# Two batch loops of an attention and expert kernel written out on every engine

## The chip, the cores and the metric

The kernel runs on one core of one Trainium2 chip. The metric is the device time of one launch in microseconds (us), lower is better. Before the change the median of three runs is 1208.37 us.

## The reference, cut to what matters

Eight images of 224x224 are cut into 1024 patches of 7x7 each, embedded into 256 features, and joined with 77 text tokens: S = 1101 tokens for each of 8 batches. One layer of attention with a single head follows, then an expert layer that picks two of eight experts for each batch.

```python
h = concatenate([patches @ W.T + b + pos, txt], axis=1)        # (8, 1101, 256)
n = layernorm(h)
q, k, v = n @ Wq.T + bq, n @ Wk.T + bk, n @ Wv.T + bv
prob = softmax(mask(q @ k.T / 16))                             # 1101 x 1101 per batch
h = h + (prob @ v) @ Wo.T + bo
x = layernorm(h)
route = softmax(softmax(mean(x, tokens) @ Wr + br) * scale)    # one row per batch
top_w, top_i = top_k(route, 2)
y = sum over the two experts of  w * (gelu(x @ W1[e] + b1[e]) @ W2[e] + b2[e])
h = h + layer_norm(y + x) * gamma + beta
```

All of it is in float32. On the matrix engine a float32 factor is split into a high and a low part, and three products stand for one.

## The kernel before, in words

Each engine has a program of its own, and counting semaphores tie them together. There are no barriers: an engine waits for a counter of another to reach a value, and the order of the work on each engine is written out by hand.

Tokens go in tiles of 128 rows. A batch has NT = 9 tiles, in NC = 3 chunks (c) of TC = 3 tiles (j); the last tile has 77 rows. t = b*9 + c*3 + j counts tiles over all batches, and most waits are for such a count plus one.

**Attention.** `batches(eng, body)` (L280) drives this stage on PE, DVE, ACT and POOL: a hardware loop over batches 0 to 6, each with three chunks, and after it batch 7, whose body leaves out the preparation of a next batch (`has_next` False). While batch b is attended, batch b+1 is embedded, normalised and turned. PE's order for a chunk (L1323 to L1376): transposes of the exponentials of tile 0 (`turn_probs`, L1155 by the line of the helper), scores of tile 1 (L1215), three embeddings of the next batch (`embed`, L1220, fed from the tile `pst`), the product with V of tile 0 (`attend`, L1286), and so on for the other tiles. The rest of the work on a tile runs beside it: DVE takes the maximum of the scores (L846) and its shift (L848, L850), ACT the exponentials (L586), ACT the high part of the transposes (PT_hi, L622), DVE the low part (PT_lo, L913). After `attend`, DVE's `finish` adds the result to Z (L873) and takes moments (L876, L878), POOL's `ln2` turns them into a scale and a shift (ve L467, rs L469, nm L472), and ACT's `normal2` makes the normalised tile x2t (L595), which POOL adds to acc (L485). In the last chunk of a batch ACT runs `normal2` for the tile c=2, j=2 at the very end of its body, and the first thing of its next body is `stage_patches` (L557), which writes `pst` for the embeddings that PE is to do next.

**Experts.** `pairs(eng, body)` (L298) drives the second stage on SP, PE, DVE, ACT and POOL: a hardware loop over batches 0, 2 and 4 with two batches in its body (p = 0, 1, which picks the weight buffers), and after it batches 6 and 7. For each of three chunks PE runs eight steps f of a first product (six matmuls, L1215) and a second product (nine matmuls, L1422), two steps of the first ahead of the second; ACT makes the gelu twice (L701, L702) and DVE the low part (L995). SP loads the weights of the next batch (`load_experts`) and stores the output.

In a loop, b is a register: semaphore values such as `NC * t + u + 1` and addresses such as `v_at(V, b, t, r)` (the half of V for b % 2) are worked out by register instructions of the engine's sequencer each time (in the trace FUSED_REGOPS, ALU_OP, MOVE; the loop's end is COMPARE_BRANCH, under the lines of the loops, L283 and L301). Outside the loops they are constants. Two lines depend on which it is, `if type(used) is not int or used > 0` (L811) and `if type(b) is not int or b` (L977), and both leave out only a wait for zero.

Of the kernel before, what the change touches and what calls it, by code (L numbers as in the profile page):

```python
# [27 lines left out]
NB = 8  # L28
# [13 lines left out]
NC = NT // TC  # L42
# [18 lines left out]
def build(nc, x, txt, Wt, bt, pos, Wq, bq, Wk, bk, Wv, bv, Wo, bo, Wr, br, W1, b1, W2, b2, gamma, beta, out):  # L61
    with ExitStack() as ctx:
# [217 lines left out]
        def batches(eng, body):  # L280


            with eng.Fori(0, NB - 1) as b:  # L283
                for c in range(NC):
                    body(b, c, True)
            for c in range(NC):
                body(NB - 1, c, False)

        def width(c):
            return LASTW if c == NC - 1 else CW  # L290
# [7 lines left out]
        def pairs(eng, body):  # L298


            with eng.Fori(0, NB - 2, 2) as b:  # L301
                for p in range(2):
                    for c in range(NC):
                        body(b + p, c, p, True)
            for p in range(2):
                for c in range(NC):
                    body(NB - 2 + p, c, p, p == 0)

        def after(b, c, p, has_next, n):

# [52 lines left out]
        def _(sp):  # L363
# [45 lines left out]
            def store(b, c, p, has_next):  # L409
# [5 lines left out]
                for j in range(TC):  # L415
# [3 lines left out]
                                 z_at(t + j, r)).then_inc(stored[j], 16)  # L419

            pairs(sp, store)
            for j in range(TC):
                sp.wait_ge(stored[j], 16 * NB * NC)
# [3 lines left out]
        def _(pool):  # L427
# [64 lines left out]
            def body(b, c, has_next):  # L492
# [9 lines left out]
                if c == NC - 1:  # L502
                    add_acc(b, c, 2)

            batches(pool, body)


# [20 lines left out]
            def ffn(b, c, p, has_next):  # L528
# [5 lines left out]
                for j in range(TC):  # L534
# [5 lines left out]
                                       ).then_inc(rs3_done, 1)  # L540

            pairs(pool, ffn)


        @block.scalar
        def _(act):
# [66 lines left out]
            def body(b, c, has_next):  # L613
# [5 lines left out]
                for j in range(TC):  # L619
# [23 lines left out]
                    if j == 2:  # L643
# [4 lines left out]
                        if c == NC - 1:  # L648
                            normal2(b, c, 2)

            batches(act, body)

            def split_w1(b, p, k):
# [38 lines left out]
            def ffn(b, c, p, has_next):  # L692
# [5 lines left out]
                for f in range(NF):  # L698
# [13 lines left out]
                    if has_next and c == 2 and f in (3, 5):  # L712
                        split_w2(b + 1, 1 - p, (f - 3) // 2)

            pairs(act, ffn)


        @block.vector
        def _(dve):
# [185 lines left out]
            def body(b, c, has_next):  # L905
                t = b * NT + c * TC
                more = has_next or c < NC - 1
                for j in range(TC):
# [30 lines left out]
                    if j == 2:  # L939
# [7 lines left out]
                        finish(b, c, 2)  # L947

            batches(dve, body)


# [515 lines left out]
```

## Time and profile before

| what | value |
|---|---|
| runs | 1208.37, 1205.63, 1208.82 us (median 1208.37) |
| profiled execution | 1206.29 us, its span 1204.5 us |
| mean granted TensorE clock | 0.971 of full speed |
| PE busy | 1135.6 us, 94% of the span |
| DVE, ACT, POOL busy | 869.8, 611.3, 444.4 us |
| instructions | 26797 |
| HBM | 23.83 MB read, 9.02 MB written |

The profiled execution is one run of its own, 2.08 us below the median of the three others. PE is the matrix engine, PEld its weight loads, which run beside the matmuls; a q behind an engine's name stands for its sequencer, which handles waits, registers and branches and is not counted as busy. A wait row tells who waited, for whom, for how long in total, how many times and the longest. "issue" is time for which the profile shows no other engine to blame.

### The profile page before, as it was taken

What the parts mean: (1) busy time and instruction counts of PE and PEld (TensorE: products, weight loads), DVE (VectorE), ACT (ScalarE), POOL (GpSimd) and SP (SyncE); (2) the same over time, 40 slices, a digit from 0 to 9 for tenths busy, and PEclk for the clock granted to TensorE, in tenths of its full rate; (3) what the DMA queues carried; (4) which work ended last, traced back from release to release, by engine and by line L of the source; (5) the groups of instructions that cost most, each with busy time, mean ns of one, the idle gap of its engine ahead of it and who ended that gap; (6) DMA issues with size and microseconds to landing.
All of it is one profiled execution on the core that took longest, in us unless ns stands there. A gap on an engine that the chain in (4) does not pass through costs nothing.

```text
span 1204.5 us, 26797 instructions
## 1 busy us (share of the span) xinstructions
PE 1135.6 (94%) x8062; PEld 1100.2 (91%) x8062; DVE 869.8 (72%) x2312; ACT 611.3 (51%) x1245; POOL 444.4 (37%) x864
## 2 busy tenths in 40 slices
PE   6789999999999999999999998299999999999997
PEld 5689999999999899899999998299999999999997
DVE  4857777777777787778777654358768776877875
ACT  2334444444444444444444433366767676676763
POOL 3313333333333333333333222044444445444453
PEclk9699999999999999999999998599999999999999
DMA  5000000000000000000000000230303303031201
GB/s 155 1 1 1 2 1 0 0 1 0 1 1 0 1 1 0 1 0 0 1 0 0 1 1 5 83 93 15 105 28 101 94 29 100 19 104 42 87 16 38
DMA packets 38875, 34.04 MB, mean 28 GB/s; under 512 B 12195, under 2 KB 34419, under 8 KB 38771
## 3 DMA queue, kind: packets, MB, share of 16 engines
q1 hardware_dynamic: 38771, 32.86, 8.9%
q8 instruction: 41, 0.67, 0.2%
q14 instruction: 63, 0.52, 0.1%
HBM read 23.83 MB, written 9.02 MB: 27 GB/s over the span
## 4 chain that ended last, share of the span: by engine, by line
PE 84%; DVE 6%; issue 4%; DMA 2%; ACT 1%; POOL 1%; SPq 1%; ACTq 0%; DVEq 0%; POOLq 0%
PE ps L1215 38%; PE ps L1286 18%; PE ps L1422 17%; PE ps L1155 7%; PE ps L1220 2%; DVE PT_lo L913 1%; DVE smax L846 1%; DMA posb<-in_L_tok_pos 1%; DMA w_raw<-in_L_ffn_W 1%; DVE vf L814 1%; DVE Z L873 1%; PE ps L1310 1%; ACT PT_hi L622 1%; DVE st L876 1%; POOL rs L469 0%
## 5 line engine op out<-in xcount | busy, mean ns | idle before, releaser
L1286 PE MATMUL ps<-V_hi,PT_hi 128*128 (+5 forms) x648 | 187.1, 289 | 1.5 <-DVE PT_lo L913 1.5
L995 DVE TENSOR_TENSOR h_lo<-gel,h_hi 128x384 fp32r<-128x384 f32 (+1 forms) x192 | 125.4, 653 | 86.8 <-ACT gel L702 81.8
L1286 PE MATMUL ps<-V_lo,PT_hi 128*128 (+5 forms) x648 | 185.1, 286 | 0.0
L1286 PE MATMUL ps<-V_hi,PT_lo 128*128 (+5 forms) x648 | 185.0, 285 | 0.0
L586 ACT ACTIVATE probs<-ps,smax 128x1101 f32<-128x1101 f32 (+1 forms) x72 | 85.0, 1181 | 168.9 <-DVE smax L850 168.9
L701 ACT ACTIVATE h_hi<-ps,b_cur 128x384 fp32r<-128x384 f32 (+1 forms) x192 | 109.2, 569 | 113.7 <-PE ps L1215 104.4
L1422 PE MATMUL ps<-w_hi,h_hi 128*128 128x256 f32 (+1 forms) x576 | 162.1, 281 | 2.4 <-DVE h_lo L995 2.4
L1422 PE MATMUL ps<-w_hi,h_lo 128*128 128x256 f32 (+1 forms) x576 | 162.0, 281 | 0.0
L1422 PE MATMUL ps<-w_lo,h_hi 128*128 128x256 f32 (+1 forms) x576 | 161.5, 280 | 0.0
L1215 PE MATMUL ps<-xT_hi,G_hi 128*128 (+3 forms) x432 | 149.2, 345 | 1.3 <-DVE G_lo L835 1.3
L1215 PE MATMUL ps<-xf_hi,w_hi 128*128 128x384 f32 (+1 forms) x384 | 131.7, 343 | 15.5 <-DVE w_lo L955 12.1
L1215 PE MATMUL ps<-xT_lo,G_hi 128*128 (+3 forms) x432 | 143.0, 331 | 0.0
L1215 PE MATMUL ps<-xT_hi,G_lo 128*128 (+3 forms) x432 | 142.8, 331 | 0.0
L913 DVE TENSOR_TENSOR PT_lo<-ps,PT_hi 128x384 fp32r<-128x384 f32 x216 | 107.0, 550 | 33.3 <-ACT PT_hi L622 30.5
L1286 PEld LDWEIGHTS ps<-V_hi,PT_hi 128*128 128x128 f32 (+3 forms) x648 | 122.4, 189 | 8.7 <-issue 8.7
L1215 PE MATMUL ps<-xf_lo,w_hi 128*128 128x384 f32 (+1 forms) x384 | 127.7, 332 | 0.0
L1215 PE MATMUL ps<-xf_hi,w_lo 128*128 128x384 f32 (+1 forms) x384 | 127.4, 332 | 0.0
L1286 PEld LDWEIGHTS ps<-V_hi,PT_lo 128*128 128x128 f32 (+3 forms) x648 | 122.7, 189 | 0.0
L1286 PEld LDWEIGHTS ps<-V_lo,PT_hi 128*128 128x128 f32 (+3 forms) x648 | 122.4, 189 | 0.0
L467 POOL TENSOR_SCALAR ve<-mv 128x1 f32<-128x1 f32 (+1 forms) x72 | 16.0, 222 | 276.4 <-DVE mv L878 276.4
L846 DVE TENSOR_REDUCE smax<-ps 128x1 f32<-128x1101 f32 (+1 forms) x72 | 93.4, 1298 | 23.9 <-PE ps L1215 23.9
L1422 PEld LDWEIGHTS ps<-w_hi,h_hi 128*128 128x128 f32 (+1 forms) x576 | 105.7, 184 | 2.7 <-issue 2.7
(177 smaller groups left out, 2906.0 us busy)
## 6 DMA issues: line engine op xcount, KB each, us to landing
w_raw<-in_L_ffn_W SPq DMA_DIRECT2D x32, 512.0 KB, 5.5
out<-Z SPq DMA_DIRECT2D x64, 128.0 KB, 1.7
b_raw<-in_L_ffn_b SPq DMA_DIRECT2D x16, 128.0 KB, 4.6
img<-in_x SPq DMA_DIRECT2D x2, 784.0 KB, 5.3
posb<-in_L_tok_pos SPq DMA_DIRECT2D x1, 1024.0 KB, 9.2
Z<-in_txt SPq DMA_DIRECT2D x1, 616.0 KB
out<-Z SPq DMA_DIRECT2D x8, 77.0 KB
wq_sb<-in_L_attn_Wq SPq DMA_DIRECT2D x1, 256.0 KB, 6.3
```

What stands on the lines that cost most here:

```text
L467: pool.tensor_scalar(ve2[0:r, j:j + 1], mv2[0:r, j, 1:2], EPS, None, ALU.add).then_inc(ve2_done, 1)
L586: act.activation(probs[0:r, 0:S].rearrange("p (a b) -> p a b", b=SW), scores[0:r], ACT.Exp, bias=smax[0:r, j, 2:3], scale=SCALE, accum_out ...
L622: act.activation(PT_hi[:, TC * u:TC * (u + 1), :].rearrange("p a b -> p (a b)"), ps[:, TB[u], 0:CW], ACT.Copy).then_inc(t_hi, 1)
L701: act.activation(h_hi[:, f % NH, 0:w], ps[:, f % 4, 0:w], ACT.Gelu, bias=b1_cur[:, f:f + 1])
L846: dve.reduce_max(smax[0:r, j, 0:1], scores[0:r], AX_XY).then_inc(max_done, 1)
L913: dve.tensor_tensor(PT_lo[:, s, :].rearrange("p a b -> p (a b)"), ps[:, TB[u], 0:CW], PT_hi[:, s, :].rearrange("p a b -> p (a b)").bitcast ...
L995: dve.tensor_tensor(h_lo[:, f % NH, 0:w], gel[:, f % NH, 0:w], h_hi[:, f % NH, 0:w].bitcast(F32), ALU.subtract).then_inc(h_lod, 1)
L1155: return pe.transpose(dst[:, 0:rows], src[0:rows], ident[0:rows, 0:rows])
L1215: m = pe.matmul(dst, lhs[a][h], rhs[r][h], start=(n == 0), stop=(n == 3 * DH - 1))
L1220: m = pe.matmul(ps[:, bank, 0:D], pst[:, j * P:(j + 1) * P], wtT[:], start=True, stop=True)
L1286: m = pe.matmul(ps[0:r, OB, 0:D], PT[0:kr, kt, 0:r], v_at(V, b, kt, kr), start=(n == 0), stop=(n == 3 * NT - 1))
L1422: ins = pe.matmul(ps[0:r, Y0 + j, 0:D], H[:, f % NH, j * P:j * P + r], w_at(W, p, k)[:, q * D:(q + 1) * D], start=(f == 0 and i == 0), sto ...
```

## The change: both loops become Python loops

`batches` and `pairs` call the same bodies in the same order, with b a number from 0 to 7. No instruction of an engine's datapath is added, removed or moved, and the arguments p and has_next are the same for every batch. The hardware loop, its branch and its registers go; every wait and address of batches 0 to 6 (and 0 to 5 of the experts) becomes a constant; each engine's program holds the bodies eight times.

```diff
         def batches(eng, body):
-            with eng.Fori(0, NB - 1) as b:
+            for b in range(NB):
                 for c in range(NC):
-                    body(b, c, True)
-            for c in range(NC):
-                body(NB - 1, c, False)
+                    body(b, c, b < NB - 1)
...
         def pairs(eng, body):
-            with eng.Fori(0, NB - 2, 2) as b:
-                for p in range(2):
-                    for c in range(NC):
-                        body(b + p, c, p, True)
-            for p in range(2):
+            for b in range(NB):
                 for c in range(NC):
-                    body(NB - 2 + p, c, p, p == 0)
+                    body(b, c, b % 2, b < NB - 1)
```

## Rows read from the trace of the kernel before

**Rows 1.** The page: busy time of the engines, and PE's granted clock in 40 slices.
```profile
PE 1135.6 (94%) x8062; PEld 1100.2 (91%) x8062; DVE 869.8 (72%) x2312; ACT 611.3 (51%) x1245; POOL 444.4 (37%) x864
...
PEclk9699999999999999999999998599999999999999
```

**Rows 2.** Waits of PE in the attention loop, 70 to 740 us: total, times, longest.
```profile
PE ps L1220 <- ACT pst L557: 5.3, 6, 1.0
PE ps L1220 <- DVE PT_lo L913: 1.6, 6, 0.3
PE ps L1286 <- DVE PT_lo L913: 1.5, 1, 1.5
PE ps L1155 <- ACT probs L586: 0.4, 1, 0.4
```

**Rows 3.** Waits of PE in the expert stage, 781 us to the end.
```profile
PE ps L1215 <- issue: 3.4, 2, 1.8
```

**Rows 4.** Sequencer instructions of the expert loop, L301: ns min/median/max, first and last start.
```profile
L301 PEldq COMPARE_BRANCH  x3: 83/4004/4120, 881.9 to 1093.2; - x3
...
L301 ACTq COMPARE_BRANCH  x3: 40/45/50, 879.2 to 1090.5; - x3
```

**Rows 5.** The same for the attention loop, L283.
```profile
L283 PEldq COMPARE_BRANCH  x7: 76/208/254, 152.1 to 672.2; - x7
...
L283 DVEq COMPARE_BRANCH  x7: 55/63/63, 156.1 to 676.2; - x7
```

**Rows 6.** Chain, expert batch 0 to 1 (no branch between): start, length, what.
```profile
828.30 1.10 PE ps L1215 x6
...
838.95 0.33 PE ps L1155 x3
```

**Rows 7.** Chain, the same steps from batch 1 to 2 (across the branch).
```profile
880.16 1.09 PE ps L1215 x6
...
884.43 1.65 issue
...
892.69 0.33 PE ps L1155 x3
```

**Rows 8.** DVE's timeline at an attention edge; in brackets idle time before and releaser.
```profile
159.02 0.16 DVE L857 RECIPROCAL smax<-smax 128x1 f32<-128x1 f32 x1 [2.83 <-issue]
```

**Rows 9.** POOL's and ACT's timelines at the same edge, batch 0 to 1.
```profile
157.47 0.26 POOL L472 TENSOR_SCALAR nm<-mv,rs 77x1 f32<-77x1 f32 x1 [0.21 <-POOL rs L469]
...
157.95 0.60 ACT L595 ACTIVATE x2t<-Z,nm,rs 77x256 f32 x1 [3.56 <-POOL nm L472]
158.57 0.52 ACT L557 ACTIVATE pst<-Z 49x384 f32 x1
```

**Rows 10.** The same two hops at the end of batch 7, behind the loop.
```profile
751.13 0.26 POOL L472 TENSOR_SCALAR nm<-mv,rs 77x1 f32<-77x1 f32 x1 [0.51 <-POOL rs L469]
...
751.54 0.60 ACT L595 ACTIVATE x2t<-Z,nm,rs 77x256 f32<-77x256 f32 x1 [8.30 <-POOL nm L472]
```

**Rows 11.** Timeline, in the loop: last matmul of `attend`, then DVE's `finish`.
```profile
144.89 0.28 PE L1286 MATMUL ps<-V_hi,PT_lo 77*128 x1
...
145.43 0.48 DVE L873 SCALAR_TENSOR_TENSOR Z<-ps,smax,Z 128x256 f32 x1 [0.84 <-PE ps L1286]
```

**Rows 12.** The same in batch 7, behind the loop.
```profile
692.95 0.28 PE L1286 MATMUL ps<-V_hi,PT_lo 77*128 77x256 f32 x1
...
693.37 0.48 DVE L873 SCALAR_TENSOR_TENSOR Z<-ps,smax,Z 128x256 f32<-128x256 f32 x1 [2.10 <-PE ps L1286]
```

**Rows 13.** Chain: transposes behind an ordinary tile, and behind the first tile of batch 1.
```profile
98.14 0.98 PE ps L1155 x9
...
164.70 1.11 PE ps L1155 x9
```

**Rows 14.** Windows of 27 `attend` matmuls at two edges: length, busy, then PEclk (1.00 full).
```profile
247.40:252.10 4.70, 4.70 (x27) 4.70 (x27) 0.64 0.01 2
161.20:164.40 3.20, 3.20 (x26) 3.20 (x27) 1.00 0.01 3
```

## The prediction

> **What bounds the kernel now.** I read the page first. PE is busy 94% of the span, DVE 72%, ACT 51%, POOL 37% [rows 1]: an edit that only spares DVE, ACT or POOL work pays nothing unless PE waits for that work. So the second view is the list of PE's waits in each stage. In some 670 us of attention it has only four entries [rows 2], and the reader is to see their counts: 6, 6, 1 and 1. PE is held up once per change of batch, seven times in all, for 5.3 + 1.6 + 1.5 + 0.4 = 8.8 us. In the expert stage the loop's entry is "issue", twice, 3.4 us [rows 3]. Everything else that a register costs lies beside PE's matmuls. The third view is the loops' own lines. The branch of the expert loop holds PE's sequencer for 4.00 and 4.12 us; its third pass, which falls through, takes 0.08 [rows 4]. The branch of the attention loop takes PE only 0.21 [rows 5], while PE still has matmuls queued. DVE's branch itself is short there [rows 5], but its next work starts only after 2.83 us of "issue" [rows 8].
>
> **The change part by part.** Counts and datapath work stay; what goes is branches, register instructions and the time before the first instruction behind a branch.
>
> *Expert loop, PE.* Two taken branches. The step without a branch, batch 0 to 1, runs from 828.30 to 838.95, 10.65 us [rows 6]; the same matmuls across the branch run from 880.16 to 892.69, 12.53 us [rows 7]. The branch costs 1.88 us and not 4.00, because PE works through its queue for the first half: it idles 1.65 [rows 7] and restarts slower by the other 0.23. The second stall idles 3.4 - 1.65 = 1.75 [rows 3, 7], with the same 0.23 it costs 1.98. Together **3.86 us**. What is late next at that place? In rows 6 nothing is, with the same body before and behind it, so all of it should come back. The other engines' branches here (ACT 0.05 [rows 4], and DVE, POOL and SP) lie behind PE's queue and I cost them at nothing: if one of them lagged, PE would idle for it near the branch, and the idle time there is "issue" alone [rows 7].
>
> A published figure is against this term. The Trainium skill, "Advanced Engine Details and Errata", section Control Flow Timing, gives a compare-and-branch as about 108 ns. By it the two branches would be worth about 0.2 us and the sum would shrink by 3.6 us; the trace agrees on ACT and DVE at best in order of size (0.045 and 0.063 us [rows 4, 5]) and differs on PE, where the measured 4.00 decides.
>
> *Attention edges.* The stall at an edge is not the branch itself. Its chain is: `attend` of tile c=2, j=1 ends on PE, DVE's `finish`, `value_sum`, ACT's V_hi, DVE's maximum and shift, ACT's exponentials, V_hi again, DVE's V_lo, `finish` of the last tile, POOL's ve, rs, nm, ACT's x2t, pst, and only then PE's `embed`. x2t of the last tile waits 3.56 us for POOL, and pst starts right behind it (157.95 + 0.60 = 158.55, pst at 158.57) [rows 9]. All these are data waits, so they stay. ACT's branch runs while x2t runs, so removing it gives nothing; DVE's 2.83 us [rows 8] end before the low parts that PE needs can start, because ACT makes PT_hi only after pst. If that cover (pst late) went, DVE's stall would be next in line, but the change removes it too.
>
> What does shrink is the register instruction in front of a hop of this chain. `attend` to `finish`: 145.43 - 144.89 = 0.54 us with registers [rows 11], 693.37 - 692.95 = 0.42 with constants [rows 12], so 0.12. nm to x2t: 157.95 - 157.73 = 0.22 [rows 9] against 751.54 - 751.39 = 0.15 [rows 10], so 0.07. The chain has two more hops from one engine to another with a register address (vf to V_hi, V_hi to V_lo), which I take at the mean of these two, 0.1 each. An edge gains 0.39, seven edges **2.7 us**. The bounds: nothing (if a hop only moves the wait to the one behind it), and the whole 8.8 us of rows 2. I stay near the lower one because the hops are measured and the rest of the chain is datapath work.
>
> *Behind each edge* the transposes take 1.11 us against 0.98 elsewhere [rows 13]: they wait a little for the exponentials, whose shift DVE issues late from registers. Six edges, **0.8 us**; between 0 and 0.8, and I take it whole since the register delay on DVE is of the same size as the hops above.
>
> *New cost.* Every engine now runs through eight copies of its code instead of coming back to one. The trace has no engine but PE and DVE leaving a loop body that large, so the price is bounded from straight pieces: below by 0 (PE's step in rows 6 is straight code, with no idle time), above by the 2.83 us of rows 8 for each stall that lands on PE's path. In batch 7, straight code, nm waited 0.51 us behind rs instead of 0.21 [rows 10, 9], a hiccup of 0.3 with no releaser. I take 0, since nearest to it are PE's own straight stretches, and keep some five hiccups (1.5 us) for the range. DMA issues and SP's order don't change. SP's waits precede the same transfers, and nothing else queues on it.
>
> *Clock.* At two of the seven edges (247.4 and 507.5) the granted clock drops to half behind the stall: 27 matmuls take 4.70 us instead of 3.20 [rows 14], at 0.64 on the mean. The other edges, with the same stall, keep 2.4 GHz; the page's slices show no other drop between 70 and 740 us [rows 1]. I leave two drops as they are (0 us); none would be -3.0, one at every edge +7.5.
>
> *Sum:* 3.86 + 2.7 + 0.8 = 7.4 us. The profiled execution took 1206.29 us (span 1204.5), so it would take 1198.9. It lies 2.08 us under the median of the three runs, 1208.37, from which the sum gives **1201.0 us**, my forecast: the clock drops differ from run to run, and I assume that the median run has as many after as before.
>
> **The rivals.**
> 1. *Only PE's branches count.* The edge chain is set by work whose start the hops don't move, and the two small terms are lost. For it: PE's waits at the edges name ACT and DVE, never "issue" [rows 2]. Against: rows 9 to 12 show the hops shorter with constants on the same instructions. 1208.37 - 3.86 = 1204.5 us. Chance 0.15.
> 2. *The shorter stall also keeps the clock.* Less idle time at an edge, no drop: a further 3.0 us, 1198.0. For it: drops come only behind these stalls [rows 14]. Against: five stalls of the same length cause none. Chance 0.13.
> 3. *Slower: straight code stalls where the loop was at home.* ACT and POOL (1245 and 864 instructions [rows 1]) turn in loops whose branch costs them 0.05 us [rows 4]; written out, they must get new code all along, as DVE does behind its branch. If such a stall of 2.83 us [rows 8] falls into the edge chain once per edge, it costs 7 x 2.83 = 19.8 and the time is 1201.0 + 19.8 = 1220.8. It decides from about four stalls on the chain: three cancel the gain (3 x 2.83 = 8.5 against 7.4), and one or two more make it slower by over 0.3%. Against: the straight last batch shows hiccups of 0.3, not 2.8 [rows 10]. Chance 0.04.
> 4. *The clock drops at all seven edges,* by another timing: 1201.0 + 7.5 = 1208.5. Chance 0.05.
> 5. *The branch's wait is taken over,* that is, PE would wait there for the next pair's weights anyway, so that the 4 us hide another wait: 1201.0 + 3.7 = 1204.7. Against: rows 6 show no such wait between batches 0 and 1, which load weights the same way. The same time would come by the 108 ns of the skill's page. Chance 0.03.
> 6. *The change doesn't do what it says,* some wait or order differs between the loop and the copies: 1208.4. The bodies get the same p and has_next, and the two tests on a number leave out only waits for zero. Chance 0.01.
>
> **How the numbers follow.** The forecast itself has 0.59. A measurement of this kernel tells about 0.3%, 3.6 us, from no change, so faster means below 1204.7. Forecast and rival 2 lie well below it (0.72); rivals 1 and 5 lie on the bound and I give 0.10 of their 0.18 to faster. Same gets the remaining 0.08, rival 4 and rival 6: 0.14. Slower is rival 3, 0.04. The range goes down to the profiled execution's 1198.9 less the clock drops, 1195.9, say 1196, and up to rival 1 with five hiccups, 1204.5 + 1.5 = 1206. It holds the forecast and rivals 1, 2 and 5, and leaves out 0.10.
>
> **What would show it right or wrong.** In the profile after, the lines of the two loops' branches and nearly all register instructions must be gone. PE's "issue" wait of rows 3 must vanish, and the step from batch 1 to 2 must be 10.65 us long, as in rows 6. `embed`'s wait for pst must still be there six times, shorter by some 0.4 us each, 3 us in all rather than 5.3; the "issue" in front of DVE's reciprocal must go with no effect of its own. If PE's waits name pst at the full 5.3 us, the second term is wrong (rival 1); if new waits of 0.3 us or more turn up with "issue" on ACT, POOL or DVE inside the edge chain, the cost of straight code was set too low; if PEclk shows more half-speed stretches at the edges than two, rival 4 holds.

## The result, and the profile after

| | before | after |
|---|---|---|
| median of 9 runs each, us | 1208.78 (1205.26 to 1213.98) | 1195.74 (1193.84 to 1202.06) |
| profiled execution, us | 1206.29 (span 1204.5) | 1195.89 (span 1194.2) |
| instructions | 26797 | 22969 |

The ratio is 0.9888, 95% interval [0.9869, 0.9907]: 1.1% faster, 13.0 us by the medians and 10.4 us between the two profiled executions. The forecast was 7.4 us and 1201.0 us; the measured time lies 0.26 us below the lower end of the range. Line numbers after are those of before less 6.

First the page after. Counts and busy times of the engines are nearly those of [rows 1], as is PEclk, whose 5 is the gap between the two stages. ACT has two instructions fewer: the trace before shows an ACT_TABLE_LOAD of 1.28 us behind each taken branch of ACT's expert loop (881.70 and 987.30 us), and the trace after has neither. So the change does take two instructions off an engine, contrary to what was said of the datapath above; the first experiment shows whether PE waited for them.

```profile
PE 1132.9 (95%) x8062; PEld 1101.3 (92%) x8062; DVE 870.3 (73%) x2312; ACT 607.4 (51%) x1243; POOL 435.8 (36%) x864
...
PEclk9699999999999999999999999599999999999999
```

A slice of PEclk is 30 us long, so a drop of 3.4 us does not show there. It does in windows over the `attend` matmuls after the change, which answer to [rows 14] (length, busy, granted clock; 1.00 is 2.4 GHz):

```profile
248.50:252.00 3.50, 3.35 (x27) 3.28 (x27) 1.00 0.01 2
503.40:508.60 5.20, 4.47 (x24) 4.47 (x25) 0.67 0.02 3
```

Of the two edges with a stretch at 1.2 GHz one is left, the second.

The waits of PE in the attention stage after, 73 to 740 us (in total, times, longest), answer to [rows 2].

```profile
PE ps L1214 <- ACT pst L551: 2.2, 6, 0.7
PE ps L1214 <- DVE PT_lo L907: 1.6, 6, 0.3
PE ps L1280 <- DVE PT_lo L907: 0.9, 1, 0.9
PE ps L1149 <- ACT probs L580: 0.4, 1, 0.4
PE ps L1209 <- DVE xs_lo L791: 0.2, 1, 0.2
```

The first four have the places and counts of before, but `pst` is waited for 2.2 us in place of 5.3: 0.52 less per edge. The fifth, 0.2 us for the low part xs_lo, is new. In the expert stage "issue" [rows 3] has gone, and the one entry left lies at its start.

```profile
PE ps L1416 <- DVE h_lo L989: 1.1, 1, 1.1
```

The chain of work from expert batch 1 to 2, after: what was the place of the branch [rows 7] now looks like [rows 6]. From 873.87 to 884.47 is 10.60 us, with no idle piece between.

```profile
873.87 1.05 PE ps L1209 x6
...
884.47 0.33 PE ps L1149 x3
```

**Where the time came from.** I cut the span into steps: a step runs from the start of a tile's first `attend` matmul (in the expert stage: a chunk's first second-product matmul) to that of the next tile. c0j0 is tile 0 of chunk 0; the edge is the step of c2j2, into the next batch.

```
step                     before                     after                  change, all batches
edge (c2j2)              10.26 to 10.27, last 8.75   9.73 x5, 10.08, 8.30       -3.28
c2j1                      9.16                       9.06                       -0.66
c0j0                     10.39; 11.73 twice         10.15; 11.64 once           -2.74
c1j0                     10.13                      10.02; 10.35 once           -0.42
c2j0                     10.24                      10.14                       -0.69
c0j1 c0j2 c1j1 c1j2       9.42 8.84 9.41 8.40        9.42 8.84 9.41 8.40        -0.05
attention, first to last attend      668.04        660.20                       -7.84
expert chunk 2           16.97; 18.85, 18.95        16.93                       -4.11
experts, first to last chunk         401.81        397.68                       -4.13
up to the first attend                75.07         78.33                       +3.25
between the two stages                38.41         36.75                       -1.66
```

In the c0j0 row the steps of 11.73 and 11.64 hold one stretch at 1.2 GHz each. One fewer is worth 11.73 - 10.39 = 1.34 us of the 2.74. The last two rows cover stretches for which the change has nothing to give; over the executions below they scatter, the first between 72.1 and 77.3 us, the second between 36.9 and 38.6, and I count neither as the change's. The two stages together gained 7.84 + 4.13 = 12.0 us, which lies inside the interval (11.2 to 15.8 us).

The hops themselves, in the timelines after. `attend` to `finish` takes 148.27 - 147.84 = 0.43 us; it was 0.54 in the loop [rows 11] and 0.42 behind it [rows 12].

```profile
147.84 0.28 PE L1280 MATMUL ps<-V_hi,PT_lo 77*128 77x256 f32 x1
...
148.27 0.48 DVE L867 SCALAR_TENSOR_TENSOR Z<-ps,smax,Z 128x256 f32<-128x256 f32 x1 [0.95 <-PE ps L1280]
```

POOL and ACT at the first edge after, against [rows 9]: from nm's end to x2t 0.15 us instead of 0.22. And pst starts at 160.90, 0.09 before x2t ends (160.99), where it used to start 0.02 behind.

```profile
159.98 0.26 POOL L466 TENSOR_SCALAR nm<-mv,rs 77x1 f32<-77x1 f32 x1 [0.21 <-POOL rs L463]
160.39 0.60 ACT L589 ACTIVATE x2t<-Z,nm,rs 77x256 f32<-77x256 f32 x1 [3.32 <-POOL nm L466]
160.90 0.51 ACT L551 ACTIVATE pst<-Z 49x384 f32<-49x384 f32 x1
```

DVE at two edges after, batch 0 to 1 and batch 5 to 6. The reciprocal carries no "issue" any more [rows 8]. At the second edge the moments (st) wait 0.50 us behind Z, where the first edge shows 157.96 - 157.82 = 0.14: this is the edge of 10.08 in the table.

```profile
157.35 0.47 DVE L867 SCALAR_TENSOR_TENSOR Z<-ps,smax,Z 77x256 f32<-77x256 f32 x1
157.96 0.42 DVE L870 BATCH_NORM_STATS2 st<-Z 77x6 f32<-77x256 f32 x1
...
158.63 0.13 DVE L851 RECIPROCAL smax<-smax 128x1 f32<-128x1 f32 x1
...
584.57 0.47 DVE L867 SCALAR_TENSOR_TENSOR Z<-ps,smax,Z 77x256 f32<-77x256 f32 x1
585.54 0.42 DVE L870 BATCH_NORM_STATS2 st<-Z 77x6 f32<-77x256 f32 x1 [0.50 <-DVE Z L867]
```

### The profile page after: what moved, and what is told of

Same layout as the page of the kernel before. It is cut to its first block, busy times and chain, and to the rows that moved or that the text cites. A ratio compares the mean times of both kernels' runs of the same rounds, so it can differ in the third digit from the quotient of the medians.

```text
span 1194.2 us, 22969 instructions
## 1 busy us (share of the span) xinstructions
PE 1132.9 (95%) x8062; PEld 1101.3 (92%) x8062; DVE 870.3 (73%) x2312; ACT 607.4 (51%) x1243; POOL 435.8 (36%) x864
## 3 DMA queue, kind: packets, MB, share of 16 engines
q8 instruction: 64, 1.05, 0.4%
## 4 chain that ended last, share of the span: by engine, by line
PE 84%; DVE 7%; issue 3%; ACT 2%; DMA 2%; POOL 1%; SPq 1%; DVEq 0%; POOLq 0%; ACTq 0%
PE ps L1209 38%; PE ps L1280 18%; PE ps L1416 17%; PE ps L1149 7%; PE ps L1214 2%; DVE PT_lo L907 1%; DVE smax L840 1%; DMA posb<-in_L_tok_pos 1%; DVE vf L808 1%; PE ps L1304 1%; DVE Z L867 1%; DVE st L870 1%; DVE V_lo L819 1%; DMA b_sb<-in_L_ffn_b 1%; ACT x2t L589 0%
## 5 line engine op out<-in xcount | busy, mean ns | idle before, releaser
L1280 PE MATMUL ps<-V_hi,PT_hi 128*128 128x256 f32 (+3 forms) x648 | 186.7, 288 | 0.9 <-DVE PT_lo L907 0.9
L989 DVE TENSOR_TENSOR h_lo<-gel,h_hi 128x384 fp32r<-128x384 f32 (+1 forms) x192 | 129.1, 672 | 77.1 <-ACT gel L696 76.7
L1280 PE MATMUL ps<-V_lo,PT_hi 128*128 128x256 f32 (+3 forms) x648 | 184.6, 285 | 0.0
L1280 PE MATMUL ps<-V_hi,PT_lo 128*128 128x256 f32 (+3 forms) x648 | 184.4, 285 | 0.0
L1209 PE MATMUL ps<-xT_hi,G_hi 128*128 128x368 f32 (+1 forms) x432 | 149.3, 346 | 1.3 <-DVE G_lo L829 1.3
L1209 PE MATMUL ps<-xT_lo,G_hi 128*128 128x368 f32 (+1 forms) x432 | 143.1, 331 | 0.0
L1209 PE MATMUL ps<-xT_hi,G_lo 128*128 128x368 f32 (+1 forms) x432 | 142.9, 331 | 0.0
L616 ACT ACTIVATE PT_hi<-ps 128x384 fp32r<-128x384 f32 x216 | 89.9, 486 | 39.9 <-PE ps L1149 39.1
```

What stands on the lines that cost most here:

```text
L616: act.activation(PT_hi[:, TC * u:TC * (u + 1), :].rearrange("p a b -> p (a b)"), ps[:, TB[u], 0:CW], ACT.Copy).then_inc(t_hi, 1)
L989: dve.tensor_tensor(h_lo[:, f % NH, 0:w], gel[:, f % NH, 0:w], h_hi[:, f % NH, 0:w].bitcast(F32), ALU.subtract).then_inc(h_lod, 1)
L1209: m = pe.matmul(dst, lhs[a][h], rhs[r][h], start=(n == 0), stop=(n == 3 * DH - 1))
L1280: m = pe.matmul(ps[0:r, OB, 0:D], PT[0:kr, kt, 0:r], v_at(V, b, kt, kr), start=(n == 0), stop=(n == 3 * NT - 1))
```

## The experiments

Two things were open. Which engine's registers and branches pay for the expert stage, the edges and the step behind an edge? And why did the ordinary steps c1j0 and c2j0, for which the prediction had nothing, shrink by 0.10 us each? Later runs ask what is left at the edges.

### One engine at a time: PE

The helpers take a flag; only PE's two loops are written out, the other engines keep the hardware loop.

```diff
-        def batches(eng, body):
+        def batches(eng, body, looped):
...
+            if looped:
+                with eng.Fori(0, NB - 1) as b:
...
-            batches(pe, body)
+            batches(pe, body, False)
...
-            pairs(pe, ffn)
+            pairs(pe, ffn, False)
```

> Only PE's two loops are written out; DVE, ACT, POOL and SP keep theirs. Theory (each engine's share adds up, and PE's is only its branches): the expert steps across a branch shrink by 1.9 to 2.0 us each, to the 16.9 us of the others; in attention nothing changes, pst's wait on PE stays near 5.3 us, PEld's 20 waits for xs_lo stay at 4.5 us; about 1204.5 us. Rival (PE's own waits against registers delay its matmuls in ordinary tiles): PEld's waits for xs_lo fall here too, and the attention stage is 2 to 3 us shorter; about 1202 us.

Measured: 1203.41 us, ratio 0.9959 [0.9935, 0.9982]. The step of expert chunk 2 takes 16.93 us in every batch, across the branches too; the edges stay at 10.26, c1j0 at 10.12, c2j0 at 10.23. The waits of PE in attention show the full wait for `pst` (lines +10 against before):

```profile
PE ps L1230 <- ACT pst L567: 5.1, 6, 0.9
```

ACT, still in its loop, keeps its table loads behind the branch:

```profile
884.44 1.28 ACT L711 ACT_TABLE_LOAD   x1 [1.60 <-DVE b_cur L971]
```

So the expert term is PE's branches: nothing takes its place, and PE did not wait for ACT's table loads. In attention the 5.3 us of [rows 2] are 5.1 here, and PE's own registers are worth little: the attention stage is 0.45 us shorter, most of it in c0j0, the step behind an edge (10.36 to 10.39 before, 10.28 to 10.30 here). There, in batch 1, PE's transposes start 0.04 us after the exponentials that they wait for, and 0.12 us after them with a register instruction in front.

### The reverse: PE in the loop, all else written out

> The mirror image: PE keeps both loops, the other engines are written out. Theory: PE idles 1.6 to 1.8 us twice in the expert stage as before, an attention edge is 0.6 us shorter, PEld's waits for xs_lo fall to about 1 us; about 1199 to 1200.5 us. Rival (PE's registers make the ordinary tiles slow): PEld's waits for xs_lo stay near 4.5 us; about 1202.5 us.

Measured: 1200.05 us, ratio 0.9923 [0.9895, 0.9951]. Edges 9.71, c0j0 10.14, c1j0 10.02, c2j0 10.13; the two expert steps across the branches 19.18 and 18.80. Waits of PE in attention, and in the expert stage behind the "..."; then PEld's waits for xs_lo in attention, in this kernel and in the one of PE alone:

```profile
PE ps L1230 <- ACT pst L567: 2.1, 6, 0.6
...
PE ps L1225 <- issue: 3.6, 2, 2.0
```

```profile
PEld ps L1225 <- DVE xs_lo L807: 1.0, 4, 0.5
```

```profile
PEld ps L1225 <- DVE xs_lo L807: 4.6, 21, 0.3
```

The other engines bring all of the attention's gain by themselves. c0j0 is as short as with PE straight too, so PE's 0.09 us is not added to theirs: with the exponentials earlier, PE's register instruction is in nobody's way. The rival, that PE's registers make the ordinary steps slow, is out. The two halves bring 5.05 and 8.41 us by their medians, 13.5 together, against 13.0 for the change: within the intervals no loss or gain by their meeting shows.

### DVE alone, ACT alone

The same flags, with False for `dve` in one kernel and for `act` in the other.

> Only DVE's two loops are written out. Theory: of the 0.63 us that an attention edge lost, the hops in front of DVE's instructions (attend to finish 0.11, moments to value_sum 0.08, V_hi to V_lo 0.14) come back here, 0.33 us an edge; PEld's waits for xs_lo fall to about 1 us; the 2.8 us that DVE stood still behind its branch were hidden and give nothing of their own; about 1203.5 us. Rival (that stall behind DVE's branch was what PE waited for): an edge is shorter by over 0.5 us from DVE alone, about 1201 us.

> Only ACT's two loops are written out. Theory: its three hops on the edge (vf to V_hi 0.09, nm to x2t 0.09, x2t to pst 0.11) come back, 0.29 us an edge, nothing else; PEld's waits for xs_lo stay near 4.5 us; about 1206 us. Rival (ACT's code alone sets the edge): 0.6 us an edge, about 1204 us.

| step, us | before | DVE alone | ACT alone | both, POOL and PE too |
|---|---|---|---|---|
| edge | 10.27 | 10.00 | 10.06 | 9.73 |
| c2j1 | 9.16 | 9.06 | 9.07 | 9.06 |
| c0j0 | 10.39 | 10.24 | 10.38 | 10.15 |
| c1j0, c2j0 | 10.13, 10.24 | 10.11, 10.23 | 10.12, 10.24 | 10.02, 10.14 |
| ratio | | 0.9989 [0.9966, 1.0012] | 0.9975 [0.995, 0.9999] | 0.9888 [0.9869, 0.9907] |

The medians were 1204.08 and 1206.89 us. The first ratio can't be told from 1, and the steps tell more than it does: DVE pays 0.27 us of an edge and 0.14 of the step behind it, ACT 0.21 of the edge, and either alone the 0.10 of c2j1 (0.33 and 0.29 of an edge were expected). Of the edge's 0.54 us 0.06 is left, which neither PE nor POOL in the loop takes back (edges of 9.71 in both). In DVE's kernel the 0.35 us hiccup is there (one edge of 10.34, one c1j0 of 10.44); in ACT's it is not. One part of what I expected fell. I had put the 0.10 us of the ordinary steps down to DVE's low part xs_lo, for which PE's weight loads wait, and with DVE straight this wait stayed. The waits of PEld in attention, first before the change, then DVE alone, then the change:

```profile
PEld ps L1215 <- DVE xs_lo L797: 4.5, 20, 0.3
```

```profile
PEld ps L1225 <- DVE xs_lo L807: 4.6, 20, 0.6
```

```profile
PEld ps L1209 <- DVE xs_lo L791: 1.1, 5, 0.5
```

The wait is real, and 15 of its 20 cases go with the change, but not through DVE's own program.

### POOL in the loop, all else written out

> The written-out kernel with POOL's two loops kept. Theory (POOL's registers stand in front of nothing that is late, since rs to nm took 0.21 us with and without them): edges stay at 9.73 us, the first step of chunk 1 at 10.02, the same time as the written-out kernel, about 1195.7 us. Rival (POOL has a share in the 0.63 us of an edge, or the 0.10 us of the ordinary tiles that neither DVE nor ACT alone gave back is POOL's): edges of 9.8 us or more, or chunk 1's first step at 10.12, about 1197 us.

Measured: 1196.13 us, ratio 0.99 [0.9871, 0.9928], by whole runs not to be told from the change. The edges stay at 9.71, but c0j0 is 10.24, c1j0 10.12 and c2j0 10.23, each 0.1 us up and the last two back at before. My theory, that POOL's registers lie off the path, fell; its rival holds. PEld's waits in attention agree:

```profile
PEld ps L1225 <- DVE xs_lo L807: 4.8, 21, 0.6
```

How does POOL reach xs_lo? The timelines of DVE's three normalisations (xn) and POOL's three additions of `bo_row`, around 110 us, before the change:

```profile
109.45 1.57 DVE L790 TENSOR_SCALAR xn<-Z,mv,rs 128x256 f32 x3
110.14 2.17 POOL L460 TENSOR_TENSOR Z<-Z,bo_row 128x256 f32 x3 [2.20 <-DVE xn L790]
```

and after it:

```profile
112.60 1.47 DVE L784 TENSOR_SCALAR xn<-Z,mv,rs 128x256 f32<-128x256 f32 x3
113.19 2.16 POOL L454 TENSOR_TENSOR Z<-Z,bo_row 128x256 f32<-128x256 f32 x3 [2.31 <-DVE xn L784]
```

POOL's first addition waits for the first xn, and starts 0.69 us after it begins before, 0.59 after: before, two register instructions of POOL's sequencer stand in between (FUSED_REGOPS, 0.05 us, and ALU_OP, 0.03), and after, none. DVE's three xn then take 1.57 and 1.47. By the line's shortest, median and longest one (ns), one of each three lasts twice as long, 0.9 us in place of 0.41:

```profile
L790 DVE TENSOR_SCALAR xn<-Z,mv,rs x72: 405/409/928, 36.3 to 658.1; 128x256 f32 x56, 128x256 f32<-128x256 f32 x8, 77x256 f32 x7, 77x256 f32<-77x256 f32 x1
```

It is the third, which lies under POOL's addition and ends 0.16 us behind it both times (111.02 and 110.14 + 0.72 = 110.86 before; 114.07 and 113.91 after). So 0.10 us later on POOL is 0.10 us later on DVE, in the `finish` behind it, in xs_lo, and in PE's weights.

The Trainium skill, "SBUF — State Buffer", section SBUF: two separate sides, says that VectorE and GpSimd share a port pair under an exclusive lock: a GpSimd instruction, or a VectorE instruction that needs the pair (one in a 2-port mode, or with two SBUF inputs), keeps it for the whole instruction if it starts first, and the other blocks. The lengths agree, with 0.41 us for an xn beside no addition and up to 0.93 beside one. Whether xn runs in such a mode no row here shows, nor that the first to start wins: before the change the third xn's record begins 0.03 us ahead of the addition's, and xn is the one that is held.

### POOL's addition moved by hand

Two kernels test this link. The first, on the straight code, puts a clear of a spare column ahead of POOL's first addition:

```diff
                 for j in range(TC):
                     r = nrows(c, j)
                     wait_apart(pool, xn_ready, t + j + 1)
+                    if j == 0:
+                        pool.memset(pad[:], 0.0)
```

> The written-out kernel with one needless small clear of a spare column (about 0.1 us) on POOL in front of the first of its three additions of bo_row per chunk. Theory (POOL's addition and DVE's third normalisation xn exclude each other, so that a later addition ends later and holds DVE longer; this is how POOL's registers reached PE): the third xn grows from 0.82 to about 0.92 us, the steps of tile 0 in chunks 1 and 2 go back from 10.02 and 10.14 to 10.12 and 10.24 us without any register. Rival (it was the register waits of POOL for something else): both stay as in the written-out kernel.

Measured, one run: 1194.46 us; c1j0 10.05, c2j0 10.18, both 0.03 to 0.04 up. The clear put the addition back by 0.03 us only, not by the time that I had supposed, and xn grew by the same:

```profile
L787 DVE TENSOR_SCALAR xn<-Z,mv,rs x72: 401/407/867, 37.1 to 652.5; 128x256 f32<-128x256 f32 x64, 77x256 f32<-77x256 f32 x8
```

(867 ns at most; 842 in the kernel after.) The direction and the one-to-one pass-on hold, but the size was poor. More is told by two chunks of this run (c = 0 of batches 5 and 6) in which the addition came only 0.90 us after the first xn's start. There the third xn was no longer than the others, and the three took 1.05 us:

```profile
422.87 1.05 DVE L787 TENSOR_SCALAR xn<-Z,mv,rs 128x256 f32<-128x256 f32 x3
...
423.77 2.14 POOL L457 TENSOR_TENSOR Z<-Z,bo_row 128x256 f32<-128x256 f32 x3
```

The second kernel, below, takes the overlap away everywhere.

### Two batches in PE's attention body

Is the branch cheap in attention (0.21 us [rows 5]) because PE has work queued there, or because the body is shorter than that of the expert loop (4 us [rows 4])? PE's attention loop gets two batches per pass; the other engines stay straight.

```diff
+            with eng.Fori(0, NB - 2, 2) as b:
+                for q in range(2):
+                    for c in range(NC):
+                        body(Even(b, 0) + q, c, True)
```

> The written-out kernel, but PE runs attention in a hardware loop with two batches in its body (taken branch twice, after batches 1 and 3), so that the body is about twice as long as in the kernel before, where the branch took 0.21 us. Theory (the branch is dear where the body is too long to be still at hand): the branch takes about 4 us as in the expert loop, PE idles some 2 us with nothing to blame, and the steps after batches 1 and 3 grow from 9.7 to 11 us or more, the others stay at 9.7. Rival (the dear branch belongs to the expert stage and its weight transfers): the branch takes 0.2 us and all edges stay at 9.7.

Measured, one run: 1195.0 us. The sequencer lines of this loop:

```profile
L302 PEldq COMPARE_BRANCH  x3: 83/3295/3909, 235.1 to 580.7; - x3
```

and PE's waits in attention:

```profile
PE ps L1185 <- issue: 3.4, 2, 2.0
PE ps L1250 <- ACT pst L587: 1.5, 4, 0.6
```

With the same edge and the same queue the branch takes 3.91 and 3.30 us in place of 0.21. So it is not the attention stage or its queue that makes the branch cheap, but the shorter body; the queue hides about half, PE idles 2.0 and 1.4 us. The two edges take 12.58 and 10.40 (11 or more was expected of both). The waits for `pst` and PT_lo, 2.2/6 + 1.6/6 = 0.64 us at an edge, are now covered by the branch (the count fell from 6 to 4), so PE loses 2.0 - 0.64 = 1.4 and 1.4 - 0.64 = 0.8 us; at the first of the two edges a stretch at 1.2 GHz from 240.1 us adds about 1.5. That makes 12.6 and 10.5. The price is not in proportion to the length: counted in the traces, a pass of PE has some 1350 instructions with one attention batch (0.21 us), 1613 with two expert batches (4.00 and 4.12) and 2594 here. It jumps somewhere between the first two, where nothing was run. Why, these rows don't say.

### What still holds the edges: ACT's last normal2

After the change PE waits at an edge because ACT makes x2t of the last tile, which waits for POOL, ahead of `pst`. x2t is needed only for a sum. So it is moved behind the first exponentials of the next batch, and POOL's addition to acc with it; all engines straight.

```diff
                 if j == 0 and c:
                     normal2(b, c - 1, 2)
+                if j == 0 and not c and b:
+                    normal2(b - 1, NC - 1, 2)
...
-            if c == NC - 1:
+            if c == NC - 1 and not has_next:
                 normal2(b, c, 2)
```

> The written-out kernel with one step moved: at a change of batch ACT makes the normalised tile x2t of the last tile (c=2, j=2) not ahead of pst but behind the first tile's exponentials of the next batch, where it already stands in chunks 1 and 2, and POOL adds that tile to acc one step later to match. Theory (what is left of an edge is PE waiting for pst behind POOL's scale and x2t): pst is ready early, PE's 2.2 us of waits for pst, 1.6 us for PT_lo and the 0.9 us of the last edge go, an edge falls from 9.73 to about 8.85 us, the length of the same step inside a batch, and no half-speed clock stretch is left between 75 and 735 us; 1188 to 1190 us. Rival (the wait in front of pst is replaced by one on the exponentials or on PT_lo, which are late at an edge too): an edge stays above 9.3 us, 1193 us or more.

Measured: 1185.39 us, ratio 0.9802 [0.9779, 0.9824] against the kernel before (1210.26 there), below the 1188 to 1190 us expected. Six edges at 8.77 to 8.80 in place of 9.73, the last at 7.20 in place of 8.30, and no stretch at 1.2 GHz between 75 and 725 us. The waits of PE between 75 and 740 us no longer name `pst` or PT_lo; what is left lies at the end of the stage, and one xs_lo:

```profile
PE ps L1153 <- DVE res L1034: 2.5, 1, 2.5
...
PE ps L1213 <- DVE xs_lo L795: 0.2, 1, 0.2
```

The attention stage takes 651.07 us, 9.13 less than with the change alone: 7.14 from the edges, 1.50 from the clock, 0.48 from the first step of batch 7.

### POOL behind all three normalisations

On top of the last kernel, POOL waits once for all three xn before it adds.

```diff
+                wait_apart(pool, xn_ready, t + TC)
                 for j in range(TC):
                     r = nrows(c, j)
-                    wait_apart(pool, xn_ready, t + j + 1)
```

> The kernel with the late x2t, and POOL waits for all three xn of a chunk before its three additions of bo_row. Theory (mutual exclusion): the third xn takes 0.41 us like the other two, PEld's last waits for xs_lo (1.0 us, 4) go; PE has little left to gain, so the same as the late x2t alone to 1 us faster, 1184.4 to 1185.4 us. Rival (the three additions in a row then hold other DVE work): steps of tile 0 grow above 10.02 and 10.14 us and the time is 1 to 2 us longer.

Measured: 1181.85 us, ratio 0.9785 [0.9757, 0.9814] (1207.68 before, there). No xn is long any more, and the three take 1.05 us in place of 1.47:

```profile
L788 DVE TENSOR_SCALAR xn<-Z,mv,rs x72: 399/406/412, 37.1 to 641.2; 128x256 f32<-128x256 f32 x64, 77x256 f32<-77x256 f32 x8
...
109.02 1.05 DVE L788 TENSOR_SCALAR xn<-Z,mv,rs 128x256 f32<-128x256 f32 x3
```

c1j0 falls from 10.02 to 9.87, c2j0 from 10.14 to 10.07, and PEld's list of waits no longer has xs_lo. The attention stage gains 1.73 us over the last kernel, to 649.34, more than the 0 to 1 us expected. That confirms the link: without the overlap the third xn costs what the others do, and PE is released earlier. The intervals of the two kernels' ratios overlap, so their order by whole runs is not shown. It is the fastest of the kernels here, 13.9 us under the change by their medians (1195.74 - 1181.85, on different chips).

## Why the prediction was wrong, point by point

**The expert branches: right.** 3.86 us forecast; the two steps gave 1.92 + 2.02 = 3.94, the five others 0.01 to 0.05 each, 4.11 in all. The step is 10.60 us long (10.65 forecast), "issue" is gone, and PE alone straight shows that no other engine was late there. The 108 ns that the Trainium skill gives for a compare-and-branch ("Advanced Engine Details and Errata", section Control Flow Timing) is not what PE paid: by it the expert stage would have gained 0.2 us.

**The edges: mechanism right, term mis-sized.** "An edge gains 0.39, seven edges 2.7 us" measured 0.54 on the edge step and 0.10 on c2j1, 0.64, and in all batches 3.28 + 0.66 = 3.94 us (with 0.35 lost to the hiccup). Measured from the last `attend` matmul of c2j1, the chain after is ahead by this much:

```
finish (Z)              0.11      V_lo                    0.42
value_sum (vf)          0.19      x2t                     0.51
V_hi, exponentials      0.28      pst                     0.62
```

I had priced four hops: `attend` to `finish`, vf to V_hi, V_hi to V_lo, nm to x2t. Two more were on the path. One is on DVE itself, from the moments to `value_sum` (0.08). The other is from x2t to pst on ACT (0.11): "ACT's branch runs while x2t runs, so removing it gives nothing" was wrong, since the branch and the register instructions behind it kept pst from starting before x2t's end. The bound that I set (0 to 8.8 us) held.

**Behind the edge: right.** 0.8 us forecast; c0j0 with DVE alone straight is 0.14 shorter, six times 0.84. The late exponentials were not the whole of it: PE's own register instruction behind them was about 0.09 of the 0.14, and PE alone straight saves that too. The rest of that step is POOL's 0.10.

**The failing step: "Everything else that a register costs lies beside PE's matmuls."** I read it from PE's waits, which had four entries [rows 2]. PEld's list of the same stage had 20 waits for xs_lo, 4.5 us. I did not weigh it, taking weight loads to be hidden. At 0.2 us each they leave no entry in PE's list, where the ends of matmuls are modelled, yet they move every matmul that follows: a step of tile 0 lost 0.10 us by them. That is 1.40 + 0.42 + 0.69 of the table less the 0.84 above, 1.7 us, for which the forecast had nothing. POOL's registers caused it, an engine busy 37% of the span [rows 1] of which I wrote that sparing its work pays nothing unless PE waits for it; PE did, through DVE.

**The clock: a term left at zero.** I kept two half-speed stretches and one was left, 1.34 us by the steps (the windows of [rows 14] had made it 1.50). Rival 2 (a shorter stall keeps 2.4 GHz) came half true here; without any stall at the edges (late x2t, alone and with POOL behind all xn) none came. That the shorter stall was the reason is not shown: PE alone straight and ACT alone straight, with the stall nearly full or less, had two stretches, PE looped, DVE alone and the late addition one each, POOL looped none, the two-batch body two. In the three kernels with the longest stalls (before, PE alone, ACT alone) the two stretches lie 259.4 us apart, three batches, though every edge stalls alike; so when an edge comes matters beside how long it stalls. The whole runs show the clock too: the record has the mean granted clock of 51 runs before (median 0.968) and of the nine after (0.971). A line through time against clock, with one slope for both, puts the two kernels 10.4 us apart at the same clock, as far apart as the two profiled executions, both at 0.971. By this estimate some 2.6 of the 13.0 us go with the clock. Without them the time would have been about 1198.4 us, inside the range; the forecast missed the range by both, a sum that was 3 us short and a clock taken as unchanged.

The account: 7.4 forecast + 0.25 experts + 1.24 edges + 0.04 behind them + 1.7 ordinary steps + 1.34 clock = 12.0 us, the gain of the two stages. Without the clock it is 10.6, beside the 10.4 us at the same clock. Of the 2.6 us that go with the clock by the medians the steps place 1.34; where the rest lies stays open.

**The rivals.** Rival 1 (only PE's branches) is out: PE looped still gained 8.4 us. Rival 3 (straight code stalls) exists in small: one stall of 0.35 and one of 0.3 us on DVE, at the edge from batch 5 to 6 and in c1j0 of batch 6, in all eight kernels where DVE is straight, and none on ACT or POOL that PE felt. At one such pair it costs 0.7 us; it decides nothing. With the late x2t PE no longer feels the first (that edge takes 8.79), and with POOL behind all xn hardly the second (9.92 against 9.87). The cause stays open. Rivals 4, 5 and 6 did not occur.

## What to carry to other kernels

A register-valued wait or address cost 0.07 to 0.14 us here at each hop of a chain that the bound engine waits for, and no time of the kernel elsewhere; so count the hops, those within one engine too, and read the waits of the weight loads beside those of the matmuls before calling a side engine hidden. Price a loop's branch by the body it returns to (0.2 us against 3 to 4 here), and by what the bound engine still has queued. Written-out loops brought 13 us, some 10 of them at the same clock; moving one step of ACT's off the path to the next batch's first work, found by asking what PE still waited for, brought some 10 more.

## What the runs showed of the hardware that I had not expected

- POOL's addition holds up DVE: a normalisation of 0.41 us that falls under it lasts until 0.16 us after its end, 0.82 to 0.93 us, so that 0.1 us on POOL becomes 0.1 us on DVE.
- On PE the same attention edge paid 0.21 us for a branch with one batch in the body (some 1350 instructions a pass) and 3.30 to 3.91 us with two (2594).
- Straight code on DVE has one stall of 0.35 us at the same place in every such execution and one of 0.3 us in the batch behind it; PE felt no other.
- ACT in its loop loaded a table again (1.28 us) after each taken branch of the expert stage, and written out it did not; PE waited for neither.
